# Edge attention: groups of 512 edges on one node tile against two lanes of 64-node classes

### Which function is being tuned?

```python
src = concat([edge_index[0], arange(n)])       # every node also has an edge to itself
dst = concat([edge_index[1], arange(n)])
xl, xr = (x @ Wl).reshape(n, 4, 64), (x @ Wr).reshape(n, 4, 64)
msg = xl[src] + xr[dst]
act = where(msg > 0, msg, 0.2 * msg)
e = einsum('ehd,hd->eh', act, att)
m = segment_max(e, dst, n)
p = exp(e - m[dst])
alpha = p / (segment_sum(p, dst, n)[dst] + 1e-16)
out = segment_sum(alpha[..., None] * xl[src], dst, n).reshape(n, 256) @ W_up
```

### Which lines change?

Edges are sorted by 20 classes of 64 targets instead of 10 tiles of 128. The chunks of 256 edges that a class fills are dealt out in order over two lanes: the first 49 chunks to lane 0, the others to lane 1. A group is now one chunk of each lane, with slots 0 and 2 of lane 0, and 1 and 3 of lane 1. Rows 0 to 63 of the running maximum and totals belong to lane 0, rows 64 to 127 to lane 1. The spreading of scores takes two slots in one product, so there are two spreads and two maxima per group for four. The running state is reset where a lane changes its class, and after each group the state is stored to DRAM; behind the loop the last state of each class is gathered, combined with a state carried from one lane to the other and with the node's own edge, and divided. The leaky activation is written as 0.6 of the message plus 0.4 of its absolute value: the linear part is scored per node ahead of the loop and comes with the gathered row (260 elements for 256), ScalarE takes the absolute value, and VectorE, not GpSimd, multiplies by `att`. The values of all four slots are scaled by ScalarE, as before. Every engine's round has a new order.

```diff
@@ sizes
-NG = 50
+NG = 49
+LANES = 2
+DEEP = 2
+LW = P // LANES
+NCLASS = -(-N // LW)
@@ prepare (VectorE, among the columns of the edge move)
-            link(v.tensor_tensor(edge_member, spread(bucket[:], 1, NT), spread(c.unit_number[0:EP, 0:NT], 2, EJ), ALU.is_equal))
+            link(v.tensor_tensor(edge_member, spread(lane_class[:], 1, NCLASS), spread(c.unit_number[0:EP, 0:NCLASS], 2, EJ), ALU.is_equal))
...
-            own_units(nc, dve, other, k, NT, NG, c.group_tile[:])
+            other(v.tensor_tensor(chunk_over[:], spread(k.units_end[:], 1, NG), spread(chunk_index[:], 2, NCLASS), ALU.is_le))
+            other(v.tensor_reduce(chunk_class[:], chunk_over[:], AX.X, ALU.add))
...
@@ attention_inputs (SyncE)
             for t in range(NT):
-                sp.wait_ge(sides_taken, t + 1)
-                sp.dma_start(left_rows[t * P:(t + 1) * P, :], both[:, t, 0:HD]).then_inc(stored, 16)
+                sp.wait_ge(parted, 5 * t + 5)
+                for l in range(LANES):
+                    for q in range(LANES):
+                        sp.dma_start(right_table[l * LW:(l + 1) * LW, LANES * t + q, :], right_parts[q * LW:(q + 1) * LW, t, :]
+                                     ).then_inc(spread_right, 16)
+                sp.wait_ge(scored, 7 * t + 2)
+                sp.dma_start(left_rows[t * P:(t + 1) * P, :], both[:, t, 0, :]).then_inc(stored, 16)
@@ attention_inputs (VectorE, score_self)
+                link(nc.vector.tensor_tensor(mine, left, c.att_linear[:].unsqueeze(1), ALU.mult))
+                link(nc.vector.tensor_reduce(linear, mine.rearrange("p t (h d) -> p t h d", h=NH), AX.X, ALU.add))
...
@@ attend (SyncE: the state of each group to DRAM)
+            def store(g, j, r):
+                sp.wait_ge(S.added, g + 1)
+                sp.dma_start(partial_rows[bass.ds(g * P, P), :], state[:, j, :]).then_inc(stored[j], 16)
@@ attend (GpSimd)
-            def weigh(g, j, r):
-                pool.wait_ge(S.leaky, g + 1)
-                nc.gpsimd.tensor_tensor(weighted[:, j % B2, :, :], leaky[:, j % B2, :, :], spread(c.att_rows[:], 1, SLOTS),
-                                        ALU.mult).then_inc(S.weighted, 1)
-            pipeline(pool, NG, [(1, weigh), (4, gather), (1, part_scores)], unroll=B)
+            pipeline(pool, NG, [(4, gather), (2, part_scores)], unroll=B)
@@ attend (VectorE)
+            def prepare(g, j, r):
+                after(dve, S.sums, g - B + 1)
+                nc.vector.tensor_tensor(member[:, j, :, :], spread(c.iota[:, 0:LW], 1, SLOTS),
+                                        spread(c.edges[:, bass.ds(g * SLOTS, SLOTS), 1], 2, LW), ALU.is_equal).then_inc(S.members, 1)
+            def weigh(g, j, r):
+                dve.wait_ge(S.absolutes, g + 1)
+                nc.vector.tensor_tensor(weighted[:, j % B2, :, :], weighted[:, j % B2, :, :], spread(c.att_rows[:], 1, SLOTS), ALU.mult
+                                        ).then_inc(S.weighted, 1)
-            def leak(g, j, r):
-                dve.wait_ge(S.positives, g + 1)
-                after(dve, S.weighted, g - B2 + 1)
-                nc.vector.scalar_tensor_tensor(leaky[:, j % B2, :, :], z_ps[:], 0.2, weighted[:, j % B2, :, :], ALU.mult, ALU.add
-                                               ).then_inc(S.leaky, 1)
-            pipeline(dve, NG, [(1, score_edges), (0, max_of_slot(0)), (-2, load_tile("total")), (-1, lower), (0, max_of_slot(1)),
-                               (2, leak), (0, max_of_slot(2)), (0, load_tile("best")), (-2, accumulate),
-                               (0, max_of_slot(3)), (4, prepare), (0, raise_best)], unroll=B)
+            pipeline(dve, NG, [(-3, accumulate), (0, max_of_slot(0)), (0, max_of_slot(1)), (-1, lower),
+                               (0, raise_best), (2, weigh), (2, score_edges), (2, add_linear), (4, prepare)], unroll=B)
@@ attend (ScalarE)
+            def take_absolute(g, j, r):
+                act.wait_ge(S.messages, g + 1)
+                after(act, S.scored, 2 * (g - B2) + 1)
+                nc.scalar.activation(weighted[:, j % B2, :, :], z_ps[:], ACT.Abs).then_inc(S.absolutes, 1)
-            pipeline(act, NG, [(-2, make_values), (3, leave_members), (0, take_rows), (2, take_positive), (-1, fade_exponential),
-                               (-1, exponentials), (3, take_member)], unroll=B)
+            pipeline(act, NG, [(-2, exponentials), (0, take_rows), (-2, make_values), (3, leave_members), (2, take_absolute),
+                               (-1, fade_exponential), (3, take_member)], unroll=B)
@@ attend (TensorE)
-                for k in range(SLOTS):
-                    ins = pe.matmul(sum_ps[:, 0:NH * HW1], member[:, j, k, :],
-                                    value[:, j % B2, k, :, :].rearrange("p h d -> p (h d)"), start=(k == 0), stop=(k == SLOTS - 1))
+                for l in range(LANES):
+                    for k in range(DEEP):
+                        s = k * LANES + l
+                        ins = pe.matmul(sum_ps[l * LW:(l + 1) * LW, 0:NH * HW1], member[:, j, s, :],
+                                        value[:, j % B2, s, :, :].rearrange("p h d -> p (h d)"), start=(k == 0), stop=(k == DEEP - 1))
-            pipeline(pe, NG, [(0, spread_scores(0)), (-1, bring_best), (3, turn_member), (3, load_tile), (0, spread_scores(1)),
-                              (0, spread_scores(2)), (-2, sum_up), (0, spread_scores(3)), (1, turn_scores), (3, make_messages)],
-                     unroll=B)
+            pipeline(pe, NG, [(0, spread_scores(0)), (-1, bring_best), (0, spread_scores(1)), (3, turn_member), (3, load_classes),
+                              (1, turn_scores), (-2, sum_up), (3, make_messages)], unroll=B)
@@ output_and_feed_forward (GpSimd)
+            for n, (low, high) in enumerate(BATCHES):
+                for t in range(low, high):
+                    pool.indirect_dma_start(out=final[:, t, :], out_offset=None, in_=partial_rows,
+                                            in_offset=bass.IndirectOffsetOnAxis(ap=c.final_place[:, t:t + 1], axis=0)
+                                            ).then_inc(final_here[n], 16)
...
-                nc.gpsimd.tensor_tensor(mean[:, j:j + 1, :, :], total[:, bass.ds(t, 1), :, 0:HW],
-                                        spread(inverse[:, bass.ds(t, 1), :], 3, HW), ALU.mult).then_inc(means, 1)
+                link(nc.gpsimd.tensor_tensor(mine, by_head(final[:, t, 0:NH * HW1])[:, :, 0:HW], spread(share[:, t, 0, :], 2, HW), ALU.mult))
+                link(nc.gpsimd.tensor_tensor(other, by_head(carry[:, 0:NH * HW1])[:, :, 0:HW], spread(share[:, t, 1, :], 2, HW), ALU.mult))
+                link(nc.gpsimd.tensor_tensor(mine, mine, other, ALU.add))
+                link(nc.gpsimd.tensor_tensor(other, by_head(both[:, t, 0, 0:HD]), spread(share[:, t, 2, :], 2, HW), ALU.mult))
+                nc.gpsimd.tensor_tensor(mine, mine, other, ALU.add).then_inc(means, 1)
...
```

More of the change, by code:

```diff
@@ L35 @@
 HW1 = HW + 1
+HL = HD + NH
+STATE = NH * HW1 + NH
 FF = 352
@@ L48 @@
 assert NPAIR <= P and 2 * NCHUNK <= HALF and 3 * NCHUNK <= 4 * NS
-assert (E + NT * (GROUP - 1)) // GROUP <= NG
+assert SLOTS == LANES * DEEP and (E + NCLASS * (DEEP * P - 1)) // (DEEP * P) <= LANES * NG and NCLASS == LANES * NT
 class Shared:
@@ L136, in _ @@
             link(nc.vector.tensor_copy(row_number[:], row_number_i[:]))
[L137 removed]
+            dve.wait_ge(iotas, 3)
+            nc.vector.tensor_scalar(c.row_select[:], wanted_row[:].rearrange("p k h l d -> p (k h) (l d)"), row_number[:, 0:1], None, ALU.is_equal)
         @block.sync
@@ new lines, in _ @@
+            other(v.tensor_copy(k.position[:], k.position_f[:]))
+            columns(OWNERS_AT, OWNERS_AT + 10)
+            v.tensor_scalar(bucket_i[:], k.position[:], P - 1, None, ALU.bitwise_and)
+            other(v.tensor_scalar(k.position[:], k.position[:], 7, None, ALU.arith_shift_right))
+            v.tensor_copy(dst_f[:], bucket_i[:])
+            other(v.tensor_copy(k.position_f[:], k.position[:]))
+            other(v.tensor_scalar(other_lane[:], k.position_f[:], float(DEEP * NG), None, ALU.is_ge))
@@ new lines, in _ @@
+            other(v.tensor_reduce(chunk_class[:], chunk_over[:], AX.X, ALU.add))
+            v.tensor_scalar(chunk_class[:], chunk_class[:], float(NCLASS - 1), None, ALU.min).then_inc(classes_known, 1)
+            dve.wait_ge(classes_known, 1)
+            columns(OWNERS_AT + 10, PACKS_AT)
+            v.memset(c.reset[:, 0:1], -BIG)
+            other(v.tensor_tensor(c.reset[:, 1:NG], chunk_class[:, 1:NG], chunk_class[:, 0:NG - 1], ALU.is_equal))
+            other(v.tensor_scalar(c.reset[:, 1:NG], c.reset[:, 1:NG], -1.0, BIG, ALU.add, ALU.mult))
@@ new lines, in _ @@
+            other(v.tensor_scalar(class_lane[:], class_end[:], float(NG + 1), None, ALU.is_ge))
+            other(v.tensor_scalar(class_first[:], class_first[:], float(NG), None, ALU.is_lt))
+            other(v.tensor_tensor(c.carry_missing[:], class_first[:], class_lane[:], ALU.mult))
```

(108 more changed lines are left out.)

261 lines of the change are left out of this document (173 added, 88 removed).

### What did one profiled run look like?

One profiled execution on the slowest core, in us unless ns is written; L12 is line 12 of the kernel. 1 busy time (PEld: TensorE's weight loads), 2 busy tenths in 40 slices (PEclk: granted clock), 3 DMA queues, 4 the chain that ended last, 5 costly groups with the idle time before them and its releaser, 6 DMA issues. The chain is left out here.

```text
span 1775.3 us, 24801 instructions
## 1 busy us (share of the span) xinstructions
PE 1525.3 (86%) x6797; PEld 910.6 (51%) x6847; DVE 1166.8 (66%) x2950; ACT 572.1 (32%) x1641; POOL 724.0 (41%) x879
## 2 busy tenths in 40 slices
PE   1699899999937999999977849999898998679997
PEld 1354677455533444444436626666666665345554
DVE  8699799498540111111117839888889888298995
ACT  5976320011111000000002216676666666211100
POOL 4000254211023566666304267777777775000000
PEclk9999999999958999999997969999999999799999
DMA  8000000421037666666114022111222242300001
GB/s 331 1 1 1 1 1 1 164 66 37 25 140 273 215 215 214 214 215 221 29 56 152 21 63 58 56 55 59 53 54 59 59 51 33 122 0 24 24 24 45
DMA packets 61186, 152.40 MB, mean 86 GB/s; under 512 B 15737, under 2 KB 26992, under 8 KB 60982
## 3 DMA queue, kind: packets, MB, share of 16 engines
q0 software_dynamic: 22960, 58.07, 12.1%
q1 hardware_dynamic: 23718, 71.25, 11.0%
q10 hardware_dynamic: 14432, 22.16, 3.7%
HBM read 116.83 MB, written 34.43 MB: 85 GB/s over the span
## 5 line engine op out<-in xcount | busy, mean ns | idle before, releaser
L1107 PE MATMUL hidden_ps<-ixing_and_expert_weights,token_turned 128*128 x544 | 238.9, 597 | 0.3 <-issue 0.2
L1433 POOL DMA_INDIRECT left_of_edge<-left_rows,gather_index x200 | 192.4, 962 | 86.6 <-issue 47.2
L1066 POOL DMA_INDIRECT edge_rows<-edge_row,source_i x160 | 189.1, 1182 | 48.8 <-issue 48.8
L1536 ACT ACTIVATE edge_value<-left_of_edge,edge_value 128x64 f32<-128x64 f32 x800 | 195.8, 336 | 0.1
L1181 DVE TENSOR_TENSOR expert_hidden<-hidden_ps,expert_bias 128x512 f32<-128x512 f32 x17 | 11.8, 691 | 259.8 <-PE hidden_ps L1107 259.8
L1107 PEld LDWEIGHTS hidden_ps<-ixing_and_expert_weights,token_turned 128*128 128x128 f32 x544 | 103.0, 192 | 124.4 <-issue 124.4
L905 PE MATMUL node_product<-mix,ixing_and_expert_weights 128*128 128x512 f32 x320 | 138.9, 592 | 1.9 <-PEq L99 1.9
L1468 DVE TENSOR_REDUCE slot_best<-score_spread_ps 128x4 f32<-128x512 f32 x200 | 136.8, 685 | 5.3 <-PE score_spread_ps L1593 5.1
L615 PE MATMUL chunk_fields<-high_one_hot,low_one_hot 125*128 125x440 f32 x320 | 122.3, 542 | 2.0 <-DVE high_one_hot L696 1.5
L1608 PE MATMUL message_ps<-left_of_edge,ident 128*128 128x256 f32 x400 | 122.8, 390 | 0.0
L1127 PE MATMUL result_ps<-expert_weight,hidden_turned 128*128 x272 | 119.6, 593 | 1.5 <-DVE hidden_turned L1194 1.5
(11 more groups left out here) (348 smaller groups left out, 2724.6 us busy)
## 6 DMA issues: line engine op xcount, KB each, us to landing
ixing_and_expert_weights<-in_L_ffn_w SPq DMA_DIRECT2D x8, 4096.0 KB, 16.4
expert_weight<-in_L_ffn_w POOLq DMA_DIRECT2D x8, 2048.0 KB
token_rows<-zeros SPq DMA_DIRECT2D x17, 512.0 KB, 7.3
slot_token<-token_rows ACTq DMA_DIRECT2D x17, 512.0 KB, 3.5
expert_rows<-expert_result ACTq DMA_DIRECT2D x17, 512.0 KB, 2.7
x_nodes<-in_x SPq DMA_DIRECT2D x9, 512.0 KB, 8.3
out<-x_nodes SPq DMA_DIRECT2D x9, 512.0 KB
expert_bias<-in_L_ffn_b SPq DMA_DIRECT2D x8, 512.0 KB, 17.3
```

The source lines that it names most:

```text
L1066: pool.indirect_dma_start(out=edge_rows, in_=c.edge_row[:, j, :], in_offset=None, out_offset=bass.IndirectOffsetOnAxis(ap=c.edge_address[: ...
L1107: ins = pe.matmul(hidden_ps[:, j, cols], token_turned[:, j, k, :], weight1[:, buffer, k, cols], start=(k == 0), stop=(k == KT - 1))
L1433: pool.indirect_dma_start(out=left[:, j, k, :], out_offset=None, in_=left_rows, in_offset=bass.IndirectOffsetOnAxis(ap=index[:, j, k:k + 1 ...
L1536: ins = nc.scalar.mul(value[:, j % B2, k, h, 0:HW], left[:, j, k, h * HW:(h + 1) * HW], value[:, j % B2, k, h, HW:HW1])
```

### What were the times without the change?

| | us |
|---|---|
| time, median of 3 runs (1771.57 to 1775.55) | 1774.61 |
| the profiled execution's own time | 1777.04 |
| its span | 1775.3 |
| busy TensorE (share of the span) | 1525.3 (86%) |
| busy VectorE | 1166.8 (66%) |
| busy ScalarE | 572.1 (32%) |
| busy GpSimd | 724.0 (41%) |

### Faster or slower?

The kernel now needs 3.5% less time.

| | before, us | after, us |
|---|---|---|
| time, median of 4 runs each | 1773.09 (1771.41 to 1775.55) | 1711.17 (1707.16 to 1712.18) |
| span of the profiled execution | 1775.3 | 1710.3 |

The ratio is 0.9645, 95% interval 0.9624 to 0.9667: faster, by about 62 us, near the 54 that were forecast. The sum inside came out quite differently.

What follows compares the result with a forecast made beforehand. The prediction took GpSimd to set the pace before, at 9.20 us a round, and VectorE after, at 7.7 us. A gain of 83 us less 29 given back left 54 net: 1721 us, range 1690 to 1757.

Steps and rivals of the forecast that it cites:

- The sum inside: Whole kernel: 83 us gained in the edge attention, 29 us given back elsewhere, 54 us net.
- this saving: Edge attention: taking the product off GpSimd cuts its round from 9.20 to 6.85 us.
- The step that failed: Edge attention after the change: VectorE, about 6 us busy plus waits between dependent steps, decides a round of 7.7 us.
- 83 forecast: Edge attention loop: gain from 50 rounds of 9.20 us becoming 49 of 7.7 us, 83 us.
- Given back: Outside the loop's steady rounds: added sorting, linear scores and table transfers, last-layer work and draining cost 29 us together.
- The draining: End of the edge attention loop: one more round of draining costs 4 us.
- The sorting by 20 classes: Ahead of the attention: doubled scans and class sums on VectorE, TensorE almost without idle time, cost about 9 us.
- The projection: Ahead of the attention: linear scores and the table's 40 transfers cost 5 us.
- The last layer: Behind the attention: ten gathers and a mean of five GpSimd operations precede the first product, costing about 11 us.
- The way to the other side: Edge attention: a loop over VectorE, ScalarE and TensorE keeps 9.2 us a round; about 1795 us; chance of slower 0.07.

### Why was the prediction right, and where its sum was not?

**The main cause.** The edge attention's rounds are paced by GpSimd, before and after the change, and the change takes a product of 2.35 us out of GpSimd's round. The prediction had GpSimd's pace before the change and this saving right; for the kernel after it named another engine. The round fell from 9.30 to 7.33 us, which gives 104 us between the first and the last group, one group fewer included. GpSimd waited for other engines only 5.0 us of 370 before and 0.7 us of 300 after. For the kernel before, the pace is read from these waits. For the changed kernel it was shown in both directions: with one more product of the same size on GpSimd, on a tile that nothing else uses, the round rose to 10.13 us and the time to 1843.5 us; with one of its four gathers left out, the round fell to 6.75 us and the time to 1679.6 us.

**The lanes' part.** The prediction said that VectorE could take the product because two of four maxima and the leaky sum go away. The runs bear this out for one order of the steps: the kernel before with only the product moved to VectorE took 1816.2 us (2.3% slower), at 10.19 us a round, with VectorE busy 87 of 100 us, VectorE and TensorE waiting for each other (24 and 30 us of 280), and GpSimd waiting 77 us. Another order of VectorE's and TensorE's steps without the lanes was not tried.

**The step that failed.** The prediction let VectorE decide the new round: 6 us of work and 1.7 us of waits between its dependent steps, 7.7 us. VectorE did not decide. Its work is 6.4 us a round (busy 87.7 of 100 us), and the waits were much smaller than allowed: with a gather left out, VectorE ran at 6.75 us a round, busy 93 of 100. What decides is GpSimd's remainder. The prediction had it, 9.20 - 2.35 = 6.85 us, and took it for slack. From the mean round of 9.30 us the remainder is 6.95 us, and the 0.38 us up to 7.33 are gathers that VectorE's product holds up (mean 1059 ns for 962, four a round). With VectorE's product replaced by an operation of the same size that reads one operand from PSUM, the mean gather was 970 ns, the round 6.97 us and the time 1697.3 us.

**Terms that were too small.** The loop gave 104 us, and its filling, not in the sum, 12 more, for 83 forecast (why the filling got shorter was not followed). Given back were 51 us for 29. That the net came so near, 65 us between the two profiled spans for 54 forecast, is in part luck: a gain 33 us larger and a price 22 us larger nearly cancel. The draining, 4 forecast, was 3.9. The other three:

- The sorting by 20 classes, 9 forecast, moved the stages behind it by 17.6 us. The prediction saw that TensorE had no idle time there, but priced too little of VectorE's added work: 128.3 us busy in the stretch (60 to 215 us) for 111.5 before (60 to 197 us). Each operation over all classes doubles (the sum shown first took 2.9 us before), and some 30 small steps are added. VectorE's columns then come late to ScalarE, which scales them (it waits 49.2 us for them, 30.3 before), and ScalarE's come late to TensorE: the waits before its column products grew from 2.0 to 15.3 us. The products themselves took 4.6 us more (126.9 for 122.3), at a granted clock of 0.97 for 1.00 in the stretch. Rows after the change:

```profile
L748 DVE TENSOR_REDUCE edge_position_f<-ixing_and_expert_weights 125x160 f32<-125x3200 f32 x1 | 5.6, 5609 | 0.0
```

```profile
L645 PE MATMUL chunk_fields<-high_one_hot,low_one_hot 125*128 125x440 f32 x320 | 126.9, 556 | 15.3 <-ACT high_one_hot L580 13.6 <-DVE high_one_hot L726 1.7
```

```profile
ACT high_one_hot L579 <- DVE high_one_hot L721: 49.2, 27, 7.5
```

- The projection, 5 forecast, grew by 11.3 us. Its pace looks to be VectorE (46 of 50 us busy from 1000 to 1050 us; 86.9 us in the whole stage for 77.1 before), and the linear scores add a product of 0.447 us, a sum of 0.420 us and an addition per tile: some 10 us over ten tiles, worked out from these and 0.17 us for the addition. The 40 transfers of the table land in 2.2 us each (median), four per tile, as the tiles are finished.
- The last layer, 11 forecast, grew by 18.3 us. The prediction counted the issue of ten gathers and the five GpSimd operations of a mean; both are there. But it took 0.96 us, the length of one gather, for the step from one to the next, which is 1.25 us: GpSimd issues all ten before its first mean, from 1450.68 to 1462.91 us, 12.2 us for 9.6. The first product begins 17.4 us after the layer's first instruction, for 5.0 before. The gathers also land late, which the prediction left out. The first two that are waited for, the last of the ten, and the first mean, after the change (start, us, what):

```profile
1450.68 0.99 POOL final_state L1869
1451.67 0.30 issue
1451.97 8.90 DMA final_state<-lane_states,final_place
```

```profile
1461.97 0.94 POOL L1869 DMA_INDIRECT final_state<-lane_states,final_place  x1 [0.30 <-issue]
1463.59 0.62 POOL L1882 TENSOR_TENSOR attention_mean<-final_state,source_share 128x256 f32<-128x256 f32 x1 [0.67 <-DVE source_share L1916]
```

These gathers take 9.0 us to land (median), for 3.0 us in the loop, beside loads of the last layer's weights that move about 400 GB/s at the time; whether the loads delay them was not tried. For the first mean this cost only 0.67 us, since GpSimd was issuing until then. It shows behind it: ScalarE waits for the second batch's shares, whose gathers land last, and takes up the first mean's product only at 1471.89 us, 3.9 us after TensorE has it ready (0.04 us before the change):

```profile
1471.70 0.28 ACT L1970 ACTIVATE source_share<-source_share 128x96 f32<-128x96 f32 x1 [9.75 <-DVE source_share L1905]
1471.89 0.35 ACT L1953 COPY attention_turned<-attention_product 128x256 f32<-128x256 f32 x1
```

That these 3.9 us are the late landing is read from the trace and was not tried by itself. With the later first product they make 16.2 of the 18.3 us; the other 2.1 come later in the layer and were not followed.

**The way to the other side** that the prediction named was a chain of waits over VectorE, ScalarE and TensorE that keeps the round at 9.2 us. The new kernel's order avoids it (7.33 us). Another order can bring such a chain about: with the product back on GpSimd, the score sum a group later and the scores' parts and their turning in the same round, the round was 12.30 us and the time 1957.3 us, with TensorE waiting 85 us of 280 for the parts and VectorE 156 us for the spreading. With the order kept and as many products on GpSimd the round was 10.13 us.

### What carries over to other kernels?

Find the engine that waits for nobody; it need not be the busiest (after the change GpSimd was busy 71 of 100 us, VectorE and ScalarE 88 each). Subtract from its round what the change takes off; that remainder is a bound, and it still decides when the engine that takes up the work has been relieved enough. Work that is moved to a nearly full engine wants that relief with it: here the move alone, in the one order tried, cost 2.3%. What a new layout of the data needs ahead of and behind the loop (sorting by more classes, gathering the results) is to be priced step by step, small operations and landing times too: here it took back 51 of 116 us.

### What did the runs show of the hardware?

A GpSimd gather that begins while VectorE runs a product with both operands in SBUF is held until that has ended. Of 161 gathers between 1120 and 1420 us, 38 began 0.07 us or more into the product of 1.22 us; 13 of these, begun 1.05 us or more into it, took 0.95 to 0.99 us, and 25 took 1.12 to 2.03 us. All 25 ended 0.81 to 0.89 us after the product, whenever they had begun. The other 123 took at most 1.01 us. One such pair in the timeline after the change:

```profile
1295.37 1.22 DVE L1568 TENSOR_TENSOR weighted_message<-weighted_message,att_rows 128x1024 f32<-128x1024 f32 x1
...
1295.59 1.81 POOL L1539 DMA_INDIRECT left_of_edge<-left_rows,gather_index  x1 [0.30 <-issue]
```

The product ends at 1296.59, the gather at 1297.40. With one operand in PSUM none of 39 gathers that began within the operation took over 1.01 us, and in the kernel before none of the 29 that began within the leaky sum, which reads PSUM, took over 0.96 us. The Trainium skill says on its page "SBUF — State Buffer", in the section "SBUF: two separate sides", that VectorE with two SBUF inputs and a GpSimd operation that reads SBUF exclude each other for the whole instruction, whichever came first; the traces agree where VectorE's product came first, as above, and where a GpSimd product came first: of the 37 score additions beside the added GpSimd product, which read both operands from SBUF, 16 began within it, took 0.96 to 1.73 us for some 0.17, and ended 0.03 us after it. Where a gather came first they do not show it: after the change 27 products began 0.12 to 0.81 us into a gather and took at most 1.23 us, and those gathers at most 1.01 us.
